# Moving the feed-forward half of the middle stage, the router and the experts two slots up in the round of a Mamba and mixture-of-experts kernel

### What is the reference?

```python
# a Mamba layer inside a residual block, under one more LayerNorm
n   = layernorm(x)                          # outer norm; h0 = n
xin, z = split(layernorm(n, g1, b1) @ in_proj_w.T)
xc  = silu(causal_conv8(xin) + conv_b)
dt, B, C = split(xc @ x_proj_w.T)
delta = softplus(dt @ dt_proj_w.T + dt_proj_b)
h_t = h_{t-1} * exp(delta_t * A) + delta_t * B_t * xc_t      # 16 states a channel
y   = (sum_n h_t[n] * C_t[n] + xc * D_param) * silu(z)
n1  = n + y @ out_proj_w.T
x   = x + n1 + relu(layernorm(n1, g2, b2) @ w1.T + b1) @ w2.T + b2
# mixture of experts
f   = layernorm(x)
p   = softmax(f @ router_w)                 # 8 logits a token
cw  = top-2 of p, scaled to sum 1, other entries 0
out = x + sum_e cw[e] * (silu(f @ w1[e]) @ w2[e])            # all 8 experts are computed
```

### Which lines change?

From the feed-forward part on, the work of a unit is listed earlier. The experts' hidden, silu, output and weighing slots all move up by two (hidden products 0 to 14 where they were 2 to 16). The feed-forward output goes from slots 12 and 13 to 10 and 11, the residual add from 14 to 12, the third norm from 15 to 13. The transposes of the third norm (`t3`) leave slot 1 of the expert round and stand in slot 14 of the middle round, and ScalarE's copy of them stands in slot 15. The second transposes, hidden products and their reads move up by one slot only. The router goes from slot 4 to slot 1 on TensorE, its head on VectorE from 4 to 2, its exponential on ScalarE from 5 to 3, its tail on VectorE from 5 to 4. VectorE's half of the split `x3T` moves from slot 1 to slot 0. The sums of the states, the output projection (slot 2) and the scan keep their slots. No operation is added, taken away or resized.

```diff
-        HIDDEN_AT = [2, 4, 6, 8, 10, 12, 14, 16]
-        SILU_AT = [3, 5, 7, 9, 11, 13, 15, 17]
-        OUT_AT = [5, 7, 9, 11, 13, 15, 17, 19]
+        HIDDEN_AT = [0, 2, 4, 6, 8, 10, 12, 14]
+        SILU_AT = [1, 3, 5, 7, 9, 11, 13, 15]
+        OUT_AT = [3, 5, 7, 9, 11, 13, 15, 17]
         ACT_WEIGHS = (0, 2, 4, 6)
-        WEIGH_AT = [6, 8, 10, 12, 14, 16, 18, 20]
+        WEIGH_AT = [4, 6, 8, 10, 12, 14, 16, 18]
-        FFN_AT = (12, 12, 13, 13)
+        FFN_AT = (10, 10, 11, 11)
...
-            turns = [("t3", (1,), EXPERT, 1, x3T_done, 1, 1), ("out", (2,), MIDDLE, 1, x1_done, 1, 1),
-                     ("delta", (3,), FRONT, 0, delta_read, 1, 1), ("router", (4,), EXPERT, 1, rlog_done, 1, 1),
-                     ("z", (5,), FRONT, 0, zs_done, 1, 1), ("t2", (6,), MIDDLE, 1, x2T_done, 1, 1),
-                     ("bc", (7,), FRONT, 0, glim_done, 1, 1), ("h0", (7,), MIDDLE, 1, hid_done, HF, 1),
-                     ("h1", (8,), MIDDLE, 1, hid_done, HF, 2), ("h2", (9,), MIDDLE, 1, hid_done, HF, 3),
-                     ("h3", (10,), MIDDLE, 1, hid_done, HF, 4), ("ffn", FFN_AT, MIDDLE, 1, res_done, 1, 1),
-                     ("t1", (12,), NORMS, 0, xnfull_done, 1, 1), ("conv", CONV_AT, NORMS, 0, xc_done, 1, 1)]
+            turns = [("router", (1,), EXPERT, 1, rlog_done, 1, 1), ("out", (2,), MIDDLE, 1, x1_done, 1, 1),
+                     ("delta", (3,), FRONT, 0, delta_read, 1, 1), ("z", (5,), FRONT, 0, zs_done, 1, 1),
+                     ("t2", (5,), MIDDLE, 1, x2T_done, 1, 1), ("h0", (6,), MIDDLE, 1, hid_done, HF, 1),
+                     ("bc", (7,), FRONT, 0, glim_done, 1, 1),
+                     ("h1", (7,), MIDDLE, 1, hid_done, HF, 2), ("h2", (8,), MIDDLE, 1, hid_done, HF, 3),
+                     ("h3", (9,), MIDDLE, 1, hid_done, HF, 4), ("ffn", FFN_AT, MIDDLE, 1, res_done, 1, 1),
+                     ("t1", (12,), NORMS, 0, xnfull_done, 1, 1), ("t3", (14,), MIDDLE, 1, x3T_done, 1, 1),
+                     ("conv", CONV_AT, NORMS, 0, xc_done, 1, 1)]
...
 # ScalarE: slot 1 of the expert round -> slot 15 of the middle round
-                    if expert is not None and n == 1:
-                        act.wait_ge(t3_mm, expert + 1)
...
+                    if middle is not None and n == 15:
+                        act.wait_ge(t3_mm, middle + 1)
...
-                    if expert is not None and n == 5:
+                    if expert is not None and n == 3:
                         act.wait_ge(rlog_done, expert + 1)
                         nc.scalar.activation(rexp[:, 0:blocks(expert), :], rlog[:, 0:blocks(expert), :], ACT.Exp).then_inc(rexp_done, 1)
-                    if middle is not None and n == 5:
+                    if middle is not None and n == 4:
                         if middle >= 1:
                             act.wait_ge(t3_mm, middle)
                         normalise(2, middle, xn2, x1)
...
 # VectorE
-                    if n == 5 and expert is not None:
+                    if n == 4 and expert is not None:
                         router_tail(expert)
...
-                    if n == 1 and expert is not None:
+                    if n == 0 and expert is not None:
                         dve.wait_ge(x3hi_done, expert + 1)
...
+                    if n == 2 and expert is not None:
+                        router_head(expert)
                     if n == 2 and middle is not None:
                         dve.wait_ge(out_mm, middle + 1)
...
-                    if n == 4:
-                        if expert is not None:
-                            router_head(expert)
...
-                    if n == 14 and middle is not None:
+                    if n == 12 and middle is not None:
                         dve.wait_ge(ffn_mm, middle + 1)
```

More of the change, by code:

```diff
@@ L610, in body @@
                         nc.scalar.activation(xnT[0][:, KC - 1:KC - 1 + length(norms)], wide(xn1, norms), ACT.Copy).then_inc(xnhi_done, 1)
-                    if expert is not None and n == 1:
-                        act.wait_ge(t3_mm, expert + 1)
-                        if expert >= 1:
-                            act.wait_ge(ehid_mm, expert * NE * FE)
-                        nc.scalar.activation(wide(x3T[0], expert), wide(pG[BANK["t3"]], expert), ACT.Copy).then_inc(x3hi_done, 1)
                     if front is not None and n == 2:
@@ L644, in body @@
                         nc.scalar.activation(wide(reld, front), wide(pG[BANK["delta"]], front), ACT.Relu, bias=bias).then_inc(delta_read, 1)
-                    if middle is not None and n == 6:
+                    if middle is not None and n == 5:
                         act.wait_ge(t2_mm, middle + 1)
@@ L672, in body @@
                         normalise_input(norms)
-                    if middle is not None and 7 <= n < 7 + HF:
-                        k = n - 7
+                    if middle is not None and 6 <= n < 6 + HF:
+                        k = n - 6
                         act.wait_ge(hid_mm, middle * HF + k + 1)
@@ L690, in body @@
                         gate(st, front)
-                    if middle is not None and n == 15:
+                    if middle is not None and n == 13:
                         act.wait_ge(t2_mm, middle + 1)
                         normalise(3, middle, xn2, xu(middle))
+                    if middle is not None and n == 15:
+                        act.wait_ge(t3_mm, middle + 1)
+                        if middle >= 1:
+                            act.wait_ge(ehid_mm, middle * NE * FE)
+                        nc.scalar.activation(wide(x3T[0], middle), wide(pG[BANK["t3"]], middle), ACT.Copy).then_inc(x3hi_done, 1)
             rounds(body)
@@ L995, in body @@
                         nc.gpsimd.tensor_tensor(of(u, front), of(delta, front), of(xc, front), ALU.mult).then_inc(u_done, 1)
-                    if n == 15 and middle is not None:
+                    if n == 13 and middle is not None:
                         invert(3, middle)
```

### Where does the old version spend its time?

One profiled execution on the slowest core, in us unless ns is written; L12 is line 12 of the kernel. 1 busy time (PEld: TensorE's weight loads), 2 busy tenths in 40 slices (PEclk: granted clock), 3 DMA queues, 4 the chain that ended last, 5 costly groups with the idle time before them and its releaser, 6 DMA issues.

```text
span 527.4 us, 7984 instructions
## 1 busy us (share of the span) xinstructions
PE 435.6 (83%) x2485; PEld 340.4 (65%) x2485; DVE 419.9 (80%) x837; ACT 410.4 (78%) x787; POOL 367.7 (70%) x409
## 2 busy tenths in 40 slices
PE   1776473686789988998889889978998998999896
PEld 0553152254567866787658676867796777888885
DVE  3366889998989799979998899899989668866331
ACT  3499766668499958995989789879985978875673
POOL 3465985997579757976788679877976775665221
PEclk9987657768689989998999999999998999999999
DMA  7652375066306540565046514651453063250000
GB/s 226 205 237 86 72 196 213 2 173 178 128 4 169 151 159 2 130 193 180 0 83 160 190 71 85 170 206 45 91 151 101 1 122 90 71 81 2 21 10 11
DMA packets 20810, 58.89 MB, mean 112 GB/s; under 512 B 2048, under 2 KB 13872, under 8 KB 15136
## 3 DMA queue, kind: packets, MB, share of 16 engines
q1 hardware_dynamic: 16640, 41.60, 22.7%
q0 software_dynamic: 4128, 16.78, 16.0%
HBM read 39.24 MB, written 2.36 MB: 79 GB/s over the span
## 4 chain that ended last, share of the span: by engine, by line
PE 40%; ACT 20%; DVE 18%; issue 9%; POOL 8%; DMA 4%; SPq 1%; POOLq 0%; DVEq 0%; ACTq 0%
PE pO L453 13%; PE pH L443 10%; ACT dA L523 6%; POOL hC L960 5%; PE pG L414 4%; PE pG L393 4%; DVE hs L834 3%; PE pG L422 3%; DMA hC<-hC 3%; DVE hC L736 2%; ACT L523 2%; PE pG L373 2%; DVE hC L741 2%; DVE ysum L748 2%; DVE pBC L729 2%
## 5 line engine op out<-in xcount | busy, mean ns | idle before, releaser
L960 POOL TENSOR_TENSOR hC<-hs,hC 128x512 f32<-128x512 f32 (+1 forms) x144 | 174.7, 1237 | 55.8 <-DVE hs L834 55.7
L834 DVE TENSOR_TENSOR_SCAN hs<-dA,pBC 128x512 f32<-128x512 f32 (+1 forms) x128 | 146.1, 1141 | 0.3
L453 PEld LDWEIGHTS pO<-m2w,hm 128*128 128x128 f32 x1024 | 123.8, 194 | 13.0 <-issue 11.2
L453 PE MATMUL pO<-m2w,hm 128*128 128x128 f32 x1024 | 128.9, 278 | 2.1 <-ACT ym L543 1.5
L443 PE MATMUL pH<-x3T,m1wp 128*128 128x512 f32 (+1 forms) x432 | 115.5, 404 | 9.3 <-ACT hm L575 9.2
L729 DVE TENSOR_TENSOR pBC<-u,pBC 128x512 f32<-128x512 f32 (+1 forms) x144 | 90.0, 626 | 33.0 <-PE pBC L425 32.6
L575 ACT ACTIVATE hm<-pH 128x512 f32<-128x512 f32 (+1 forms) x144 | 72.6, 548 | 39.4 <-PE pH L443 38.4
L443 PEld LDWEIGHTS pH<-x3T,m1wp 128*128 128x128 f32 x432 | 76.0, 196 | 29.3 <-ACT hm L575 11.5
L425 PE MATMUL pBC<-bc,sel 96*128 96x512 bf16 (+1 forms) x144 | 57.0, 401 | 45.2 <-DVE hs L834 43.7
L523 ACT ACTIVATE dA<-delta,negA 128x512 f32<-128x512 f32 (+1 forms) x144 | 84.5, 666 | 0.2
L940 POOL TENSOR_TENSOR xs<-xs,ym 128x512 f32<-128x512 f32 (+1 forms) x36 | 44.2, 1229 | 29.5 <-DVE ym L806 29.5
(11 more groups left out here) (106 smaller groups left out, 654.8 us busy)
## 6 DMA issues: line engine op xcount, KB each, us to landing
hC<-crows SPq DMA_DIRECT2D x28, 1024.0 KB, 4.7
hC<-hC POOLq DMA_DIRECT2D x14, 1024.0 KB, 7.0
hC<-crows SPq DMA_DIRECT2D x8, 512.0 KB, 3.8
hC<-hC POOLq DMA_DIRECT2D x4, 512.0 KB, 5.3
out<-xs SPq DMA_DIRECT2D x7, 256.0 KB, 5.7
hid<-in_moe_w SPq DMA_DIRECT2D x1, 1024.0 KB, 6.3
m2w<-in_moe_w SPq DMA_DIRECT2D x1, 1024.0 KB, 6.7
xs<-in_x SPq DMA_DIRECT2D x2, 256.0 KB, 2.9
```

What stands on the lines that cost most here:

```text
L453: last = nc.tensor.matmul(tok(pO, j), hm[:, (e % 2) * FE + f, j * P:(j + 1) * P], m2w[:, e, f, :], start=(f == 0), stop=(f == FE - 1))
L834: nc.vector.tensor_tensor_scan(hs[:, n % R_H, 0:length(scan)], dA[:, n, 0:length(scan)], wide(B_bank(scan, n), scan), carry[:, n:n + 1] if ...
L960: nc.gpsimd.tensor_tensor(hC[:, n, 0:length(scan)], hs[:, n % R_H, 0:length(scan)], hC[:, n, 0:length(scan)], ALU.mult).then_inc(hC_done, 1)
```

### What were the times without the change?

| what | value |
|---|---|
| time, median of 3 | 525.66 us |
| the profiled execution, its time / its span | 529.21 us / 527.4 us |
| TensorE matmul (PE), busy | 435.6 us, 83% |
| VectorE (DVE), busy | 419.9 us, 80% |
| ScalarE (ACT), busy | 410.4 us, 78% |
| GpSimd (POOL), busy | 367.7 us, 70% |
| chain that ended last, by engine | PE 40%, ACT 20%, DVE 18%, issue 9%, POOL 8%, DMA 4% |
| mean granted TensorE clock | 0.922 of full speed |

### What happened to the run time?

Slower: a run takes 25.6% more time than it did.

The changed kernel takes 659.34 us (median of 4 runs, 655.21 to 663.45) against 525.18 us before (median of 4, 522.68 to 526.64): a ratio of 1.2561, 95% interval 1.2444 to 1.2678. The forecast was 530 us. The four runs after the change fall into two pairs, 655.21 and 655.59 us at a mean granted clock of 0.851, and 663.08 and 663.45 us at 0.837, so a difference of less than 8 us between two single runs shows little.

A forecast was written before the change was run, and what follows sets the result against it. The prediction took full rounds as nearly filled by TensorE (50.96 us) and VectorE (50.64 us) of 56.00. It summed 525.7 + 7 (six full rounds) - 2.5 (fill and drain) = 530 us, range 517 to 542 us.

The forecast's parts named there:

- no work is removed or added, so the change only reorders the 5 us of waits in a round: In a full round TensorE is busy 50.96 us of 56.00; about 5 us are waits, which the change only reorders.
- TensorE will stand before expert 0's hidden product for x3T, the x1 add comes 3.5 us later, some 2.5 us are given back, net about 1 us a round: At the round boundary, expert products moved away delay the x1 add 3.5 us; 2.5 returned, net about 1 us later.
- the way to 517 us: Opposite case: early ffn, third norm and x3T half feed TensorE at the boundary, waits shrink 1 us a round; faster 0.34.
- VectorE wants the exponential one scan earlier, up to 1.9 us a round: In slot 4 a scan (1.21 us) and a drive (0.69) fall behind VectorE's wait for the router's exponential, up to 1.9.
- more than half vanishes in idle time, fill and drain give 2.5 us back: Of 2.9 us a round, 1.2 stay in six full rounds, 7 us; earlier experts and shorter drain return about 2.5.

### Why was the prediction wrong?

The forecast was 530 us, slower, in a range of 517 to 542 us; the kernel takes 659.34 us for 525.18, a ratio of 1.2561 (1.2444 to 1.2678). The direction was right; the size was missed by far.

**The main cause of the 134 us.** The engines take their instructions in order, and the new slots put several of TensorE's products directly behind the operations of other engines that make their operands, with too little of its own work in between. In one full round its waits rose from 5.0 to 16.0 us. Its matmuls became slower as well (50.96 us busy before, 55.87 after), because behind several of these waits the granted clock is low. The two together are the growth of the round, 55.96 us before and 71.86 after. That waits of TensorE cost this time is shown by three runs of the changed kernel in which some of them were taken away; a fourth shows the part of the clock:

- With VectorE's half of x3T (the split input of the experts) written ahead of the sums of the states, TensorE's wait for it fell from 31.1 to 1.8 us and the kernel took 621.3 us, 38 less. TensorE's busy time fell by 21.6 us with it.
- With the transposes of the third norm one slot later, TensorE's wait for a norm fell from 40.9 to 16.9 us and the kernel took 625.8 us, 34 less. TensorE's busy time fell by 7.5 us.
- With both it took 606.4 us, 53 less and not 72: 14.5 us of the wait for x3T came back, since VectorE now stands 24.5 us for ScalarE's copy, which comes behind the later transposes.
- With products of constants in three of the waits, which leave the waits as they are and keep the clock up, it took 625.4 us, 34 less. The mean granted clock was then 0.923, as before the change (0.922), and the kernel still 98 us above the one before. So the low clock is about a quarter of the 134 us. It overlaps with the gains of the first three runs, in which the clock rose too.

**The step "no work is removed or added, so the change only reorders the 5 us of waits in a round".** This is the step that failed first, in both of its halves. The waits were not reordered but tripled, to 16.0 us. And the same instructions took TensorE 47.3 us longer over the whole span (435.6 to 482.9 us), which no sum of durations from the old profile holds. In the old round the granted clock was 0.97 on average; in the new one it was 0.90, and 0.74 in the ten microseconds around the second transposes. The 16 matmuls of an expert's output took 3.75 us there and 2.02 us at full clock, close to the ratio of the two levels, 1.2 and 2.4 GHz. The Trainium skill, "TensorE: Matmul & The Clock Gate", section "HAM oscillation — how this bites in real kernels", describes a kernel in which the wait for DMA ahead of each short group of matmuls sends the clock back to half rate. The trace agrees in part, with waits for ScalarE and VectorE in place of DMA: behind the 4.09 us wait an expert's output product took 3.67 us, but behind the 3.53 us wait nine convolution matmuls took 2.35 us, at full clock (2.44 us for nine in the old round).

**The step "TensorE will stand before expert 0's hidden product for x3T, the x1 add comes 3.5 us later, some 2.5 us are given back, net about 1 us a round".** The place was right, the size was not. From the start of the last sum of the states to that of the x1 add it was 5.04 us before the change and 12.36 after: 7.3 us more, where the prediction had 1. The hidden product of expert 7 and the output product of expert 6 used to cover the time in which VectorE makes its sums. Without them TensorE stands 4.09 us. Its three products ahead of the output projection then run at a low clock: 1.93 us for expert 0's hidden product and 3.67 for the output product, where the prediction had 1.56 and 1.95, and 2.92 us for the router, which the prediction named there and gave no price (it took 1.59 us before the change). After them the output projection waits another 1.32 us until VectorE has read the router's logits. Moving VectorE's half of x3T ahead of the sums was by itself worth 38 us.

**What the prediction left out: the two norms of the middle stage.** It named the early feed-forward and third norm as what would keep TensorE fed at the boundary, the way to 517 us. They did the opposite. Before, the transposes stood two slots behind ScalarE's third norm (slot 15, and slot 1 of the next round); afterwards they stand one slot behind it (13 and 14). In the round shown the norm ran from 336.03 us on, behind three decays, and TensorE waited 3.53 us for it. One slot later for the transposes was worth 34 us. The other end of the middle stage, which the prediction did not price, costs as well. With only the middle stage's later half moved (second norm to third norm), and the third norm's transposes, the router and the experts where they had been, the kernel already took 572.5 us, 48 us more than before. With only the second norm, its transposes and their read one slot up it took 555.4 us, 28 us more: TensorE then waits 1.34 us for those transposes in each full round, and VectorE 29.3 us in all for the router's exponential, which ScalarE makes behind them. Which of the two waits makes the 28 us no run separates.

**The step "VectorE wants the exponential one scan earlier, up to 1.9 us a round".** The wait appeared (18.1 us in eight waits, 4.2 before), but where it was made shorter little or nothing came of it. With the router's tail put back one slot, beside the two edits at the seam (x3T ahead of the sums, third transposes later), the time rose from 606.4 to 617.0 us: VectorE's wait fell by 10.8 us, and TensorE's before the expert outputs grew by 6.1. With only the middle half moved, taking the exponential ahead of the second norm cut VectorE's wait from 27.0 to 3.5 us and the time by 7.8. Putting the router behind the output projection, again beside the two edits, did not help either (612.3 for 606.4 us).

**The step "more than half vanishes in idle time, fill and drain give 2.5 us back".** The full round grew by 15.9 us, where 1.2 was to be left. A gain from the shorter fill and drain can't be seen. The first output projection starts at 87.59 us before and 87.61 after, the second at 135.90 and 146.36. The last stretch, from the last output projection to the end, was 43.7 us before (483.72 to 527.4) and is 47.2 us (606.57 to 653.8).

**What stays open.** Some 82 us are left with both edits at the seam. In one round of that kernel (271.95 to 336.62 us) TensorE still waits 11.0 us, in eight pieces between 0.60 and 2.65 us, the longest for the router's logits to be read. No run took these away one by one, so that they are the rest of the cause is argued from the sum of the round, not shown. How the 48 us of the middle half split between its waits and the clock is open in the same way; the order of the exponential is at most some 8 of them.

### What carries over to other kernels?

In a software pipeline written as lists of slots, a product that is moved keeps its time only if its operand is still made early enough, so for each product that moves, list its producer's slot, engine and what stands ahead of it there, before and after. Where two groups of matmuls used to cover a chain on another engine, moving them away exposes that chain. Add to every new wait of TensorE a share for the matmuls behind it at low clock, and test it with products of constants in the wait: here they alone gave 34 of 134 us back.

### What did the runs show of the hardware that was not expected?

- Adding work made the kernel faster: 174 matmuls of constants more, 659.34 to 625.43 us, at a clock of 0.97 for 0.90 in a full round.
- Short waits close together did as much as one long wait. Behind 1.65, 1.33 and 1.24 us, with matmuls between them, an expert's 16 output matmuls took 3.75 us; behind 4.09 us they took 3.67. Yet behind a single 3.53 us wait the nine convolution matmuls took 2.35 us, at full clock, and in the run with products of constants in other waits the same nine, behind the same wait (3.54 us), took 3.89 us. So the length of a wait alone did not tell whether the clock would be low behind it.
- Moving the second norm, its transposes and their read by a single slot, nothing else, took the kernel from 527.6 to 555.4 us.
